# Attention core of a graph network: the six score products of a tile issued in two steps instead of one

**Profile.** The page is one execution under the profiler, slowest core; times in us unless marked ns, Lnnn a source line. Parts: engine busy times, 40 slices in busy tenths (PEclk is TensorE's granted clock), DMA queues, the critical chain, the costliest instruction groups (busy, mean ns, idle before and its releaser), DMA issues. The chain is left out here.

```text
span 5039.0 us, 80358 instructions
## 1 busy us (share of the span) xinstructions
PE 4213.8 (84%) x30415; PEld 3114.4 (62%) x30415; DVE 2414.0 (48%) x4456; ACT 1277.2 (25%) x2773; POOL 516.8 (10%) x724
## 2 busy tenths in 40 slices
PE   4775399999999399999999797888568828879998
PEld 4775255555555255555555686787458717767777
DVE  7664533333333433333333445539842472347774
ACT  2332211111111111111111221138611421117773
POOL 4663000000000000000000000000100030012220
PEclk9887599999999699999999899889789967989999
DMA  1334411111110211111110111414332231422312
GB/s 40 83 88 127 136 46 53 53 51 52 51 51 22 79 46 54 54 51 53 50 51 22 51 38 57 147 63 139 115 107 71 65 109 59 135 63 65 85 44 85
DMA packets 339375, 354.10 MB, mean 70 GB/s; under 512 B 165717, under 2 KB 287767, under 8 KB 338882
## 3 DMA queue, kind: packets, MB, share of 16 engines
q1 hardware_dynamic: 206478, 262.20, 17.9%
q0 software_dynamic: 10528, 52.71, 3.2%
q10 hardware_dynamic: 122004, 34.01, 3.0%
HBM read 271.30 MB, written 77.41 MB: 69 GB/s over the span
## 5 line engine op out<-in xcount | busy, mean ns | idle before, releaser
L819 PE MATMUL rgcn_sums<-rgcn_counts,x_part 128*128 128x512 f16 (+1 forms) x5760 | 1022.3, 339 | 6.1 <-issue 6.1
L819 PEld LDWEIGHTS rgcn_sums<-rgcn_counts,x_part 128*128 128x128 f16 x5760 | 560.9, 98 | 459.3 <-issue 8.4
L791 PE MATMUL rgcn_prod<-rgcn_w_hi,rgcn_m_hi 128*128 128x384 f16 x2160 | 707.1, 327 | 22.8 <-issue 14.3
L791 PE MATMUL rgcn_prod<-rgcn_w_lo,rgcn_m_hi 128*128 128x384 f16 x2160 | 707.0, 327 | 0.0
L791 PE MATMUL rgcn_prod<-rgcn_w_hi,rgcn_m_lo 128*128 128x384 f16 x2160 | 707.0, 327 | 0.0
L849 ACT ACTIVATE rgcn_m_hi<-rgcn_mean 128x512 f16<-128x512 f32 (+1 forms) x324 | 172.7, 551 | 1774.0 <-DVE rgcn_mean L883 1632.6
L894 DVE SCALAR_TENSOR_TENSOR rows<-rgcn_prod,rgcn_unscale,rows 128x384 f32<-128x384 f32 x360 | 221.9, 617 | 576.7 <-PE rgcn_prod L791 576.7
L883 DVE TENSOR_TENSOR rgcn_mean<-rgcn_sums,rgcn_inv 128x512 f32<-128x512 f32 (+1 forms) x288 | 161.0, 586 | 672.1 <-PE rgcn_sums L819 662.1
L204 PE MATMUL adj_acc<-adj_hot_column,adj_hot_source 128*128 128x144 f16 x4000 | 305.3, 237 | 99.4 <-ACT adj_count L360 77.3
L204 PEld LDWEIGHTS adj_acc<-adj_hot_column,adj_hot_source 128*128 128x128 f16 x4000 | 287.6, 104 | 102.9 <-issue 92.1
L791 PEld LDWEIGHTS rgcn_prod<-rgcn_w_hi,rgcn_m_hi 128*128 128x128 f16 x2160 | 212.1, 98 | 165.7 <-issue 17.0
(11 more groups left out here) (381 smaller groups left out, 7923.4 us busy)
## 6 DMA issues: line engine op xcount, KB each, us to landing
rgcn_counts<-edge_counts SPq DMA_DIRECT2D x320, 128.0 KB, 2.1
rgcn_w_raw<-L_gnn_W POOLq DMA_DIRECT2D x16, 2304.0 KB, 9.6
edge_counts<-adj_stage ACTq DMA_DIRECT2D x80, 320.0 KB
agg_counts<-all_counts SPq DMA_DIRECT2D x80, 256.0 KB, 2.6
res_none<-no_edge SPq DMA_DIRECT2D x20, 640.0 KB, 4.5
agg_counts<-all_counts SPq DMA_DIRECT2D x90, 128.0 KB, 2.1
experts_raw<-L_ffn_W SPq DMA_DIRECT2D x8, 1152.0 KB, 5.7
rgcn_counts<-edge_counts SPq DMA_DIRECT2D x160, 56.5 KB, 1.8
```

The source lines that it names most:

```text
L791: last = pe.matmul(prod[h][:, 0:HD], a[k][:, f, at], b[w_k][:, f, half(h)], start=f == 0 and b is w_hi and a is m_hi, stop=f == KB - 1 and ...
L819: last = pe.matmul(sums[f][:, 0:width(c)], part[:, s, f * P:(f + 1) * P], counts[:, s % CS, 0:width(c)], start=s == 0 and part is x_hi, st ...
```

**Starting point.**

- time, median of 3 runs: 5046.93 us (5043.26 to 5049.72)
- profiled execution, its own time: 5040.68 us
- its span in the trace: 5039.0 us
- TensorE matmul busy, whole span: 84%
- VectorE, ScalarE, GpSimd busy, whole span: 48%, 25%, 10%
- attention core, score reductions (120) from first to last: 4486.7 to 4904.4 us
- last products with the values: 4940.9 us
- busy from 4526 to 4908 us (382 us): TensorE, VectorE, ScalarE, GpSimd: 375.45, 299.64, 290.61, 108.61 us

**Reference program.**

```python
q, k, v = (qkv[0], qkv[1], qkv[2])
attn = jax.nn.softmax(jnp.einsum('bhqd,bhkd->bhqk', q, k) * scale, axis=-1)
out = jnp.einsum('bhqk,bhkd->bhqd', attn, v)
```

**Modification.** In each group of three steps, the four score products of the first two banks are issued at the end of the second step (`part == 1`), and the two of the third bank at the end of the third (`part == 2`), where all six were before. The wait for the reduction of the tile before stands ahead of the first bank, and so moves one step forward with it; the wait for `rows_s` stays ahead of the third bank. The signal `scored` still comes after the third bank. The number and the form of all products stay as they are.

```diff
                     j, part = NT + (n + AHEAD) // 3, (n + AHEAD) % 3
-                    if j < HEADS * NT and part == 2:
-                        if j % NT == 0:
+                    if j < HEADS * NT and part:
+                        if j % NT == 0 and part == 2:
                             pe.wait_ge(rows_s, j // NT)
-                        scores(j, (0, 1, 2))
+                        scores(j, (0, 1) if part == 1 else (2,))
                     if part == 1 and j % NT == 0 and j <= HEADS * NT:
                         turn_shift(j // NT - 1)
```

**Estimate beforehand.** The prediction took TensorE to bound the core, busy 48.81 of 50 us. Added waits of 31 us less 6.5 us covered made about 25 us slower: 5072 us, 8 times in 10 between 5058 and 5086.

**Effect.** The kernel needs nearly the same time, 0.42% more.

The kernel with the change took 5070.68 us (median of 5 runs, 5063.81 to 5071.74), that of before 5048.67 us beside it (5 runs, those of the table above among them). The ratio is 1.0042, with a 95% interval of 1.0031 to 1.0053: slower by 22 us, 0.4%. The profiled execution's span is 5062.2 us against 5039.0.

A forecast was written before the change was run, and what follows sets the result against it.

The forecast's parts named there:

- TensorE sets the pace: In the core, TensorE is busy 48.81 of 50 us, and the change leaves its own work the same.
- The wait in steps of three: Before a tile's first score product, in steps of three query tiles: TensorE would stand 0.37 us per tile for VectorE's reduction.
- The wait in steps of four: Before a tile's first score product, in steps of four query tiles: TensorE would stand 0.14 us per tile for VectorE's reduction.
- the forecast mean of 0.293 us: Steady part, 107 tiles: wait per tile, two thirds at 0.37 us and one third at 0.14, 31 us in all.
- The wait for the shift: At the 11 changes of head, before TensorE's transpose: 6.5 us of waiting in all, covered by two banks of scores.
- The sum: Whole kernel: 31 us of added waits less 6.5 us covered, about 25 us slower.
- The other side: VectorE's reduction starts or releases sooner, TensorE never stands, only 6.5 us fall away: 5040 us, no measurable change; chance 0.08.

**Why the prediction was right, and where its sum was off.**

**The main cause.** The kernel got slower by 22 us (5048.67 to 5070.68) because TensorE's first score product of a tile, which overwrites the banks that VectorE still reduces, came one step earlier, and TensorE then stood and waited for the reduction. The forecast said so, with 5072 us. Moving that wait alone one step forward, with all six products still together, cost the same (5065.46 us, ratio 1.0043 against 1.0042). Cutting the reduction from 1.46 to 0.69 us, by taking the largest of only 512 of the 1250 keys, made the split free (5029.91 us against 5027.91 in the order before with the same short reduction). Issuing the products in three steps, with one step less again before the wait, cost 109 us.

In what follows a step is one `turn` (the scores formed again for three or four query tiles) with the `products` of four steps before, three steps make one score tile, and a tile's time is the distance from the reduction before to its own; the tiles of a head are counted from 0 to 9.

**TensorE sets the pace, and the split adds no work to it.** This was forecast from its busy time (48.81 of 50 us) and from the order of the products. It held: with the reduction cut to 0.69 us every tile but the first of a head takes the same time in both orders, within 0.02 us.

**The wait in steps of three: forecast 0.37 us a tile.** Tiles 1 and 2 of a head measured 3.69 us against 3.31, that is 0.38. The forecast had read that the reduction of a tile, with a release of 0.05 us, is over at 4719.93, while the two steps that are left lead TensorE to the wait at 4719.56. That is what happened: 0.31 us from the last score product to the reduction, 1.46 us of it and 0.05 us of release outlast two steps of 0.72 us. In the kernel before, the next tile's first weights loaded at 4720.28, 0.35 us after the release; a step of 0.72 us less turns these 0.35 us to spare into 0.37 us of waiting:

```profile
4718.42 1.46 DVE L2488 TENSOR_REDUCE attn_least<-attn_banks 128x1 f32<-128x1250 f32 x1 [0.92 <-PE attn_banks L2370]
...
4720.28 0.19 PEld L2368 LDWEIGHTS attn_banks<-attn_k_twice,attn_q_both 128*128 128x128 f32 x1
```

**The wait in steps of four: forecast 0.14 us a tile, measured none in full steps of four.** This is the term that was mis-sized. The forecast read it from steps whose `turn` had four query tiles while their `products`, four steps behind, still had three. For the tile behind that very reduction it came true: tile 4 went from 3.74 to 3.89 us. It does not hold for full steps of four. The weight loads of such a step and of the full steps of four that follow, in the timeline of the kernel before:

```profile
4703.91 0.19 PEld L2389 LDWEIGHTS attn_banks<-attn_q_both,attn_k_twice 128*128 128x128 f32 x1
4704.74 0.19 PEld L2389 LDWEIGHTS attn_banks<-attn_q_both,attn_k_twice 128*128 128x128 f32 x1
...
4707.11 1.46 DVE L2488 TENSOR_REDUCE attn_least<-attn_banks 128x1 f32<-128x1250 f32 x1 [0.42 <-PE attn_banks L2370]
4707.75 0.19 PEld L2389 LDWEIGHTS attn_banks<-attn_q_both,attn_k_twice 128*128 128x128 f32 x1
4708.68 0.19 PEld L2389 LDWEIGHTS attn_banks<-attn_q_both,attn_k_twice 128*128 128x128 f32 x1
```

The mixed step takes 0.83 us, a full one 0.93. The reduction ends at 4707.11 + 1.46 = 4708.57, with the release at about 4708.62, and TensorE comes to the place of the wait at 4708.68: nothing is lost. So tiles 5 and 6 of a head took 3.92 and 3.77 us, against 3.93 and 3.78 before. Over tiles 1 to 9 of a head the wait came to 2.14 us, where nine times the forecast mean of 0.293 us is 2.64; with 0.37 us for two thirds of the tiles and nothing for the rest it would be 2.22. Two kinds of step are still too few: tiles 3, 4, 7, 8 and 9 lost between 0.15 and 0.46 us each.

**The wait for the shift, covered at each change of head: forecast 6.5 us in all, off the sum.** It happened. The two banks of scores that now stand ahead of the transpose cover the wait: the first tile of a head went from 4.10 to 3.85 us, and where the wait for the reduction was moved without splitting the products it stayed, 4.19 us. In the trace TensorE's transpose had waited 6.5 us for the shift in 11 places before, and 0.6 us in one after.

**The sum.** Forecast per head: 10 x 0.293 - 6.5 / 11 = 2.34 us; measured: 37.77 - 35.88 = 1.89 us. All of the difference lies in tiles 1 to 9. In the core as a whole the loss was 20.4 us where about 25 were forecast; the remaining 1.6 of the 22 us lie within the spread of the runs.

**The other side.** The forecast named as the strongest way to no loss a reduction that starts or releases sooner. It did neither. It starts 0.31 us after the last product's start, with the change as before (4718.10 to 4718.42, 0.32 us). The release is the 0.05 us that had been read at the start of the core: the next weights load at 4707.82, the reduction having ended at 4707.77. Only at a change of head is it longer, 0.11 us (4704.04 against 4703.93); why is not shown.

**What to carry to other kernels.**

With one set of buffers between two engines, what counts is the work that the writer has between its last write of one tile and its first write of the next; it must outlast the reader and both hand-overs. Spreading the writes over more steps takes away just that work (a step of 0.72 us here, where there were 0.35 us to spare in steps of three), so before splitting a block, subtract the step from the slack, in each kind of step by itself. If the writer's engine is full already, as here, the split has little to win even where nothing waits (with the reduction cut to 0.69 us, 5029.91 us with the split and 5027.91 without).

**What the runs showed of the hardware that was not expected.**

TensorE's busy time hides most of what it lost. Two windows of 250 us of the core, of before and then of after (stretch; PE, PEld, DVE, ACT, POOL busy and instructions; clock; DMA; GB/s):

```profile
4600.00:4850.00 250.00, 245.82 (x2944) 191.20 (x2941) 196.36 (x294) 189.93 (x420) 71.17 (x70) 1.00 0.33 75
```

```profile
4600.00:4850.00 250.00, 242.86 (x2798) 184.65 (x2797) 187.99 (x277) 187.09 (x398) 67.51 (x66) 1.00 0.33 75
```

In the same time 2798 matmuls were recorded instead of 2944, 5% fewer, but the matmuls' busy time fell by 1.2% only; the weight loads' fell by 3.4%. The modelled end of the matmul before a wait covers a part of the wait: the one at 4707.82 above is listed with 0.18 us for the matmul and 0.30 us for its weights. So the waits that the trace lists for matmuls on the reduction and the shift went from 6.5 to 12.3 + 0.6 = 12.9 us, where the core got 20.4 us longer. For the weight loads the same lists (4526 to 4908 us of before in the line below) went from 7.9 to 17.7 + 3.8 + 0.7 = 22.2 us, 14.3 more:

```profile
PEld attn_banks L2377 <- DVE attn_shift L2498: 7.9, 11, 0.7
```

The Trainium skill, "Perfetto Trace Analysis", section "Identifying the Most-Contended Engine", says that matmul busy share is not a good measure of how close one is to the limit, and names the weight loads' busy share beside the rate of work as the better one. The trace agrees: the weight loads show nearly three times the fall, though still less than the 5%. The distance from tile to tile showed the loss most directly.

The reduction over 512 columns took 0.69 us and over 1250 columns 1.46 us, which is (1.46 - 0.69) / 738 = 1.04 ns for each further column.
